# Experts chosen before the second softmax, first tokens transposed between two sums, and a reordered last normalisation

### Which function is being tuned?

```python
x = x + gnn(layernorm(x), adj)             # x: 8 batches x 1024 tokens x 128
x = x + ffn(layernorm(x))                  # z = layernorm(x) below

# gnn: 5 layers of
m = h @ weight[l]; agg = A^T @ m; h = gru_cell(agg, h)

# ffn, on z
logits = mean(z, axis=1) @ Wr + br         # one row of 8 experts per batch
rw = softmax(logits)
scale = where(loads > capacity, capacity / loads, 1.0)
rw = softmax(rw * scale)
top_w, top_i = top_k(rw, 2)
top_w = softmax(top_w)
y = sum_k top_w[k] * (gelu(z @ W1[e_k] + b1[e_k]) @ W2[e_k] + b2[e_k])
out = layer_norm(y + z) * gamma + beta
```

### What was edited?

Four things are done. (1) In the router, the two largest entries are looked for in the scaled first softmax, before the second exponential, and SP reads the first batch's expert numbers directly from that result. (2) The first batch's tokens are loaded during the last pair, transposed on TensorE between the two lanes' sums and split in the first part, into tiles of the first part. (3) The second lane's first statistics are taken after the last state has been added. (4) For the last batch, the normalisation of the batch before is done after the first half's residual and not within the units, and GpSimd's order is adapted.

```diff
@@ first part, SP, last pair
+                        if last:
+                            sp.wait_ge(a_compared, CHUNKS * PAIRS)
+                            sp.wait_ge(x1z_stored, 64)
+                            for i in range(2):
+                                sp.dma_start(z_in[i], batch(z_dram, i)).then_inc(z_in_loaded[i], 16)
@@ first part, TensorE, sums
+                    pe.wait_ge(z_in_loaded[0], 16)
+                    pe.wait_ge(cand_done, S_PAIR * PAIRS)
+                    pe.wait_ge(pre_done, S_PAIR * PAIRS)
                     for lane in range(2):
                         col = (KB + 1) * lane
+                        if lane == 1:
+                            for h in range(2):
+                                for k in range(HK):
+                                    tr = nc.tensor.transpose((ps_hn, ps_in)[h][:, k * P:(k + 1) * P], z_in[0][:, h * HK + k, :], ident[:])
+                                tr.then_inc(zt_done, 1)
@@ first part, ScalarE
                     nc.scalar.activation(warm[:], ones[0:1, 0:1], ACT.Exp)
+                    for h in range(2):
+                        act.wait_ge(zt_done, h + 1)
+                        nc.scalar.activation(zT_hi[:, half(h)], (ps_hn, ps_in)[h][:], ACT.Copy).then_inc(zt_hi_done, 1)
@@ first part, VectorE
                     half_stats(1)
-                    half_stats(2)
                     dve.wait_ge(trans_done, S_PAIR * PAIRS)
                     final_state(PAIRS - 1, 1, 1)
+                    half_stats(2)
                     half_stats(3)
+                    for h in range(2):
+                        dve.wait_ge(zt_hi_done, h + 1)
+                        nc.vector.tensor_tensor(zT_lo[:, half(h)], (ps_hn, ps_in)[h][:], exact(zT_hi[:, half(h)]), ALU.subtract).then_inc(zt_split, 1)
@@ second part, SP
-                sp.wait_ge(dve_step, 14)
-                gather((0, 0))
+                sp.wait_ge(dve_step, 8)
+                first = [sp.value_load(top_i[0:1, k:k + 1], min_val=0, max_val=E - 1) for k in range(TOP_K)]
+                for k in range(TOP_K):
+                    sp.dma_start(w_raw[0][:, k, 0:F], W1[first[k]]).then_inc(w1_loaded[0][k], 16)
...
+                sp.wait_ge(dve_step, 15)
                 gather((0, 1))
@@ second part, GpSimd, end
-                for h in range(2):
-                    whole_half((B // 2 - 1, 0), h)
+                whole_half((B // 2 - 1, 0), 0)
+                n = 2 * (B - 2) + 1
+                deviations((B // 2 - 1, 0), 1)
+                add_beta(LAST_BATCH, 0)
                 add_beta(LAST_BATCH, 1)
-                for h in range(2):
-                    deviations(LAST_BATCH, h, 6 * (B - 1) + 1 + h)
+                deviations(LAST_BATCH, 0, True)
+                pool.wait_ge(out_normed, n + 1)
+                nc.gpsimd.tensor_tensor(res[1][:], res[1][:], gamma_all[:].unsqueeze(1).to_broadcast([P, HK, D]), ALU.mult).then_inc(out_step, 1)
+                deviations(LAST_BATCH, 1, True)
+                pool.wait_ge(out_step, 3 * n + 2)
+                nc.gpsimd.tensor_tensor(res[1][:], res[1][:], x_res[0][:, hblocks(1), :], ALU.add).then_inc(out_step, 1)
@@ second part, TensorE
-                tokens_to_features((0, 0), 0)
                 pe.wait_ge(dve_step, 20)
...
                 first_product((0, 0), 1)
-                tokens_to_features((0, 0), 1)
                 first_product((0, 0), 2)
@@ second part, VectorE, units
-                    if u == 4 and not is_first(bt):
+                    if u == 4 and not is_first(bt) and not last:
                         apply_norm(previous(bt), 1)
@@ second part, VectorE, router
-                step_done(nc.vector.tensor_reduce(logit_max[:, 1:2], rw2[:], AX_X, ALU.max, negate=True), 7)
-                last_z(range(3, 5))
-                dve.wait_ge(act_step, 2)
-                step_done(nc.vector.reciprocal(inv_total[:, 1:2], total[:, 1:2]), 8)
-                step_done(nc.vector.tensor_scalar(rw2[:], e2[:], inv_total[:, 1:2], None, ALU.mult), 9)
-
-                step_done(nc.vector.max(top[:], rw2[:]), 10)
-                step_done(nc.vector.max_index(top_i[:], top[:], rw2[:]), 11)
...
+                step_done(nc.vector.max(top[:], rw2[:]), 7)
+                step_done(nc.vector.max_index(top_i[:], top[:], rw2[:]), 8)
+                step_done(nc.vector.tensor_scalar(neg_top[:, 0:1], top[:, 0:1], -1.0, None, ALU.mult), 9)
+                step_done(nc.vector.tensor_copy(top_f[:], top_i[:]), 10)
                 for k in range(TOP_K):
                     ins = nc.vector.tensor_scalar(onehot[:, k, :], iota_e[:], top_f[:, k:k + 1], None, ALU.is_equal)
-                step_done(ins, 17)
+                step_done(ins, 11)
+                dve.wait_ge(act_step, 3)
+                step_done(nc.vector.reciprocal(inv_total[:, 1:2], total[:, 1:2]), 12)
+                step_done(nc.vector.tensor_scalar(top2[:], top_e[:], inv_total[:, 1:2], None, ALU.mult), 13)
+                step_done(nc.vector.tensor_scalar(neg_top[:, 1:2], top2[:, 0:1], -1.0, None, ALU.mult), 14)
+                dve.wait_ge(pe_step, 4)
+                step_done(nc.vector.tensor_copy(expert_row[:], ps_rows[0:1, 0:C]), 15)
+                last_z(range(3, 5))
+                dve.wait_ge(act_step, 4)
+                step_done(nc.vector.reciprocal(inv_total[:, 2:3], total[:, 2:3]), 16)
+                step_done(nc.vector.tensor_scalar(top_w[:], top_w[:], inv_total[:, 2:3], None, ALU.mult), 17)
...
-                split_tokens((0, 0), 0)
@@ second part, VectorE, end
-                for h in range(2):
-                    add_residual(LAST_BATCH, h, last_res[:, hblocks(h), :])
...
+                add_residual(LAST_BATCH, 0, last_res[:, hblocks(0), :])
+                apply_norm(previous(LAST_BATCH), 1)
+                add_residual(LAST_BATCH, 1, last_res[:, hblocks(1), :])
+                times_gamma(0)
+                times_gamma(1)
+                last_sum(0)
+                last_sum(1)
```

More of the change, by code:

```diff
@@ L69, in build_gnn_ffn @@
         zsum = sb("zsum", [P, B, D])
+        a_raw = sb("a_raw", [P, 2, N])
+        a_mat0 = sb("a_mat0", [P, KB, N], F32R)
+        z_in = [a_raw[:, i].rearrange("p (k d) -> p k d", d=D) for i in range(2)]
+        zT_hi, zT_lo = a_mat0[:, 0, :], a_mat0[:, 1, :]
+        z_in_loaded = [sem(f"z_in_loaded{i}") for i in range(2)]
+        zt_done, zt_hi_done, zt_split = sem("zt_done"), sem("zt_hi_done"), sem("zt_split")
         neg_half = sb("neg_half", [P, KB])
@@ L130, in build_gnn_ffn @@
             sem = sem_in(phase1)
-            a_mat = [sb(f"a_mat{n}", [P, KB, N], F32R) for n in range(2)]
+            a_mat = [a_mat0, sb("a_mat1", [P, KB, N], F32R)]
             a_next = sb("a_next", [P, CHUNKS, N], U8)
-            a_raw = sb("a_raw", [P, 2, N])
             w_cur = [sb(f"w_cur{n}", [P, 2 * G], F32R) for n in range(2)]
@@ L1013, in build_gnn_ffn @@
             w_lo = [sb(f"w_lo{i}", [P, TOP_K, 2 * F], F32R) for i in range(2)]
-            z_in = [sb(f"z_in{i}", [P, KB, D]) for i in range(2)]
             z_res = [sb(f"z_res{i}", [P, KB, D]) for i in range(2)]
             x_res = [sb(f"x_res{i}", [P, KB, D]) for i in range(2)]
-            zT_hi, zT_lo = sb("zT_hi", [P, N], F32R), sb("zT_lo", [P, N], F32R)
             act_out = [sb(f"act_out{i}", [P, HW]) for i in range(4)]
@@ L1030, in build_gnn_ffn @@
             expert_row = sb("expert_row", [1, C], U32)
-            z_in_loaded = [sem(f"z_in_loaded{i}") for i in range(2)]
             z_res_loaded = [sem(f"z_res_loaded{i}") for i in range(2)]
@@ L1038, in build_gnn_ffn @@
             onehot, w_dense = sb("onehot", [B, TOP_K, E]), sb("w_dense", [B, E])
-            top_e, top_w = sb("top_e", [B, TOP_K]), sb("top_w", [B, TOP_K])
+            top_e, top_w, top2 = sb("top_e", [B, TOP_K]), sb("top_w", [B, TOP_K]), sb("top2", [B, TOP_K])
+            neg_top = sb("neg_top", [B, 2])
             w_diag = sb("w_diag", [B, TOP_K, B])
@@ L1054, in build_gnn_ffn @@
             w1_hi_done, w2_hi_done, w1_split, w2_split = (sem(n) for n in ("w1_hi_done", "w2_hi_done", "w1_split", "w2_split"))
-            zt_done, zt_hi_done, zt_split = sem("zt_done"), sem("zt_hi_done"), sem("zt_split")
             l1_done, gelu_done, g_hi_done, g_split = (
@@ L1060, in build_gnn_ffn @@
             out_step, rstd_done, out_normed, x_beta = (sem(n) for n in ("out_step", "rstd_done", "out_normed", "x_beta"))
-            last_out = sem("last_out")
+            last_out, end_step = sem("last_out"), sem("end_step")
             out_stored = [sem(f"out_stored{h}") for h in range(2)]
@@ L1127, in refill @@
                     sp.wait_ge(zt_done, 2 * number(bt) + 2)
-                    sp.dma_start(z_in[parity][:], batch(z_dram, number(bt) + 2)).then_inc(z_in_loaded[parity], 16)
+                    sp.dma_start(z_in[parity], batch(z_dram, number(bt) + 2)).then_inc(z_in_loaded[parity], 16)
                 def store(bt, h):
@@ L1138, in residuals @@
```

(49 more changed lines are left out.)

### What does the profiler show before the change?

The page is one execution under the profiler, slowest core; times in us unless marked ns, Lnnn a source line. Parts: engine busy times, 40 slices in busy tenths (PEclk is TensorE's granted clock), DMA queues, the critical chain, the costliest instruction groups (busy, mean ns, idle before and its releaser), DMA issues. The chain is left out here.

```text
span 862.3 us, 12679 instructions
## 1 busy us (share of the span) xinstructions
PE 798.5 (93%) x3711; PEld 651.0 (75%) x3711; DVE 659.9 (77%) x1388; ACT 461.0 (53%) x729; POOL 291.4 (34%) x298
## 2 busy tenths in 40 slices
PE   4989999999999999999999999999999978887783
PEld 3778888887788888887888888888888867665662
DVE  4978767778976776888777778866666666899897
ACT  2634444486344445863444468544444328988872
POOL 1546000006870000089500002830000043788886
PEclk9999999999999999999999999999999967999997
DMA  9662223222612223225222231221001028464433
GB/s 296 250 186 86 70 89 108 69 92 68 207 67 91 98 78 116 61 91 164 91 88 88 91 109 43 91 68 37 18 18 36 1 73 236 140 182 139 122 89 95
DMA packets 75440, 89.30 MB, mean 104 GB/s; under 512 B 4420, under 2 KB 57110, under 8 KB 75414
## 3 DMA queue, kind: packets, MB, share of 16 engines
q1 hardware_dynamic: 70198, 77.76, 28.4%
q0 software_dynamic: 2880, 10.49, 4.0%
q10 hardware_dynamic: 2336, 0.76, 0.4%
HBM read 74.44 MB, written 14.55 MB: 103 GB/s over the span
## 5 line engine op out<-in xcount | busy, mean ns | idle before, releaser
L423 PE MATMUL ps_agg<-a_mat,nat_hi 128*128 128x512 f32 x608 | 237.8, 391 | 0.0
L423 PE MATMUL ps_agg<-a_mat,nat_lo 128*128 128x512 f32 x608 | 236.7, 389 | 0.0
L423 PEld LDWEIGHTS ps_agg<-a_mat,nat_hi 128*128 128x128 f32 x608 | 114.2, 188 | 23.6
L423 PEld LDWEIGHTS ps_agg<-a_mat,nat_lo 128*128 128x128 f32 x608 | 114.2, 188 | 23.5
L829 DVE SCALAR_TENSOR_TENSOR cand<-ps_hn,bias_hh,cand 128x512 f32<-128x512 f32 x78 | 58.5, 750 | 73.4 <-ACT cand L634 72.9
L665 ACT ACTIVATE hT_hi<-hT 128x512 fp32r<-128x512 f32 x62 | 39.2, 632 | 140.0 <-DVE hT L871 140.0
L333 POOL DMA_DIRECT2D x_dram<-xbuf x6 | 5.6, 940 | 315.0 <-DVE xbuf L795 315.0
L650 ACT ACTIVATE cand<-cand,bias_ih 128x512 f32<-128x512 f32 x78 | 56.6, 725 | 91.4 <-DVE cand L832 91.4
L634 ACT ACTIVATE cand<-ps_r,bias_rz 128x512 f32<-128x512 f32 x78 | 53.7, 688 | 81.0 <-PE ps_r L441 80.1
L879 DVE TENSOR_TENSOR hT_lo<-hT,hT_hi 128x512 fp32r<-128x512 f32 x62 | 45.3, 731 | 43.4 <-ACT hT_hi L665 43.4
L441 PE MATMUL ps_in<-agg_hi,w_cur 128*128 128x512 f32 x160 | 69.5, 434 | 0.0
(11 more groups left out here) (235 smaller groups left out, 1815.4 us busy)
## 6 DMA issues: line engine op xcount, KB each, us to landing
a_raw<-in_adj_dram SPq DMA_DIRECT2D x50, 512.0 KB, 3.4
w_cur<-wc_dram SPq DMA_DIRECT2D x38, 384.0 KB, 3.7
a_next<-in_adj_dram SPq DMA_DIRECT2D x8, 512.0 KB, 9.4
xbuf<-in_x_dram POOLq DMA_DIRECT2D x8, 512.0 KB, 4.6
z_in<-z_dram SPq DMA_DIRECT2D x8, 512.0 KB, 4.3
w_raw<-in_L_ffn_W_dram SPq DMA_DIRECT2D x32, 128.0 KB, 2.3
z_res<-z_dram SPq DMA_DIRECT2D x8, 512.0 KB, 4.6
x_res<-x_dram SPq DMA_DIRECT2D x8, 512.0 KB, 5.8
```

The source lines that it names most:

```text
L423: mm = nc.tensor.matmul(ps_agg[h][:], part[lane][:, k, :], a_mat[lane][:, k, half(h)], start=(k == 0 and part is nat_hi), stop=(k == KB - ...
```

### How long did it take before?

| what | before |
|---|---|
| median of 3 runs (lowest to highest) | 863.22 us (862.91 to 864.37) |
| the profiled execution's own time, its span | 863.95 us, 862.3 us |
| TensorE matmul busy, share of the span | 798.5 us, 93% |
| VectorE busy, share of the span | 659.9 us, 77% |
| ScalarE busy, share of the span | 461.0 us, 53% |
| GpSimd busy, share of the span | 291.4 us, 34% |
| mean granted TensorE clock, share of full speed | 0.98 |

### What did the forecast say?

The prediction took two stretches, between the parts and at the tail, to be bound by chains of small dependent steps; +1.9 - 0.8 - 1.4 = -0.3 us gave 862.9 us, no measurable change, range 861.2 to 864.6 us.

### Did it help?

About level: a run takes 0.40% more time than it did.

The changed kernel took 866.47 us (median of 7 runs, 865.28 to 868.88) beside 863.07 us for the kernel before (862.48 to 864.37, 7 runs): a ratio of 1.0040, 95% interval 1.0027 to 1.0052. It is slower by 3.4 us. The profiled execution took 866.47 us, and its span is 864.9 us, 2.6 us over that of before (862.3 us). The profiles account for these 2.6 us; the rest of the 3.4 us between the medians is in no profile.

The account below looks back on a forecast made before the run.

Parts of the forecast that it names:

- The count of two stretches: Whole program: the change acts only between the parts and at the tail, +1.9 - 0.8 - 1.4 = -0.3 us.
- The eight transposes between the two lanes' sums: End of the first part: TensorE is the limit, so eight transposes add about 1.9 us to the router's chain.
- The router and the first products: After the router: earlier expert numbers, no token splitting and no second four transposes give 0.8 us back in all.
- The tail: Last batch: normalisation behind the first residual stops delaying the last split; 1.5 us gained, less 0.1 for a store.
- the late normalisation's own time: At the tail: the last residual, moved from 853.18 to about 851.7, is limited by this normalisation's 1.95 us.
- the store of the batch before: At the tail: a store now landing among the last two costs 0.1 us of the gain.
- The slow outcome: Transposes cost their full 2.2 us, weights gate first products as before, three late stores collide: 865.2 us; slower, chance 0.12.

### Why was the prediction wrong?

The main cause of the slowdown is not in the work that the change moves but in where it puts a tile. The kernel before with the first lane's adjacency tile and the raw adjacency tile moved to their new places, and no instruction changed, took 865.47 us and not 863.00 us (ratio 1.0035, where the whole change has 1.0040). The change with these tiles padded back to their old remainder by 1,024 bytes took 863.91 us (1.0010, interval 1.0001 to 1.0020). In the first part TensorE is busy 99% of the time, so starts of the first lane's matmuls that lie up to 3.3 ns farther apart (230.0 and not 226.7 ns), with what that delays in the matmuls behind, come out as 2.1 us: from the sixth to the last tanh of the candidate states, which ScalarE takes once in every slot of the first part, the change took 615.04 us and the kernel before 612.93 us.

1. **The count of two stretches.** The prediction said that the change acts in the passage between the parts and at the end, summed only these, and came to -0.3 us. This step failed. It put the first part's loop at nothing without a reason, and never asked what the new place of the two shared tiles does to the loop that reads one of them for 600 us. The term that was left out is the largest net loss of any stretch, +2.1 us.

2. **The eight transposes between the two lanes' sums, forecast at +1.9 us.** The mechanism was right: TensorE is the limit there. The stretch from the last tanh to the reduction of the token sums, from which the router starts, grew by 1.46 us. Without the transposes, and all else as changed, it was 1.33 us shorter (13.43 beside 14.76 us); the other 0.13 us are the new order of the statistics. The transposes held TensorE for 1.74 us, but part of that covers a wait that the new order makes: without them the sums of the second lane started only 0.24 us later than the transposes had, and then ran 3.58 and not 3.41 us.

3. **The router and the first products, forecast at -0.8 us.** The direction was right, the size was -1.15 us. The earlier request for weights gave little by itself: the mixing weights ended 0.34 us earlier against the sums, and the mixing chain, not the weights, leads to the first product. Another 0.25 us came between the mixing weights and the first product, where a split of tokens stood before. The remaining 0.56 us lie behind the first product, where four transposes stood before; no run took these apart.

4. **The tail, forecast at -1.4 us.** Two halves, one right and one wrong. The chain of the last batch did get shorter, by 2.52 us up to VectorE's last sums, which is more than was said. The prediction took 1.95 us as the late normalisation's own time; with the change it took 1.30 us. In the kernel before, the first of its four operations had taken 1.18 us, until 848.74 us, just behind an addition of GpSimd that ended at 848.66, and the others 0.33 us each. But the prediction allowed 0.1 us for the store of the batch before, "that now lands among the last two", and that store took it all back: +2.99 us from the last sums to the end, so +0.47 us in all. GpSimd's last addition reads two tiles while VectorE runs its last eight operations, and takes 3.40 us; the same addition for the half before, beside VectorE's statistics, took 1.27 us. SP issues stores in the order of the program, so the finished last batch waited behind it until 860.66 us. With only that store moved behind the others, the end came 3.95 us behind the last sums instead of 5.78 us, and the kernel took 865.07 us; the other 1.2 us are that store's own late release, behind the long addition.

   The Trainium skill, "SBUF — State Buffer", section "Who interferes with whom", says that a VectorE instruction with two SBUF inputs contends with a GpSimd instruction that reads SBUF. This trace agrees in the duration: the addition's 1.27 us and VectorE's 2.18 us make 3.45 us, and 3.40 us were recorded, with VectorE no longer than the 2.18 us of before.

With the four terms as measured, less the placement, the sum is 1.46 - 1.15 - 2.52 + 2.99 = +0.8 us. The changed kernel with the tiles padded back was 0.9 us slower than the kernel before, which agrees. The slow outcome that the prediction did name, with a chance of 0.12, had the transposes at their full 2.2 us, the weights still gating and the late stores colliding. Of these only the stores came, and they do not make the bulk of the loss.

TensorE's clock is not the cause. Its granted share was 1.00 (2.4 GHz) through the whole stretch between the two tanh marks, before and after. Around TensorE's wait of 2.44 us for the last state it fell to 0.50 (1.2 GHz), for 23.9 us from 697.35 us on before and for 27.3 us from 697.93 us on with the change; but the padded kernel, with 23.9 us at 0.50, has the same 14.76 us to the reduction and 139.32 us from there to the next-to-last second product.

What stays open is why the remainder of the address matters. The tiles that TensorE loads as weights in these matmuls begin at remainder 576 of 1,024 as well, so the address itself, its distance from the weights' address, or what other engines access meanwhile may decide. Shifts of 64 and 128 bytes gave 614.92 and 616.06 us for the stretch beside 612.93 us. No run changed the remainder of the weights' tiles.

### What carries over to other kernels?

When a change allocates, resizes or reorders tiles, compare the pitch of matmuls, the time from one start to the next, that it does not touch; here up to 1.5% on half of the aggregation matmuls was the largest net loss, 2.1 us, and padding gave it back. Work put ahead of a step on the engine that sets the end costs its time less what it hides in a wait that is really there in the trace, here 1.3 of 1.7 us. Where one queue issues stores in program order, a half-finished one must not stand ahead of the last ones, above all when the addition that it waits for runs beside VectorE's operations on two tiles.

### What did the runs show of the hardware?

TensorE's matmuls of 128x512 with rounded float32 operands started 226.7 ns apart with the moving tile at remainder 576 of 1,024 bytes, up to 230.0 ns apart with 64 bytes more, and up to 232.7 ns apart with 128 bytes more (3.40, 3.45 and 3.49 us over 15 intervals), with the same instructions in the same order. All three are at the full granted clock, 1.00 in that stretch in all of these traces. At remainder 576 the stretch took 612.93 and 612.86 us in two kernels with the tile in two regions, at 640 it took 614.91 to 615.04 us in five traces, and at 704 it took 616.06 us in one.

GpSimd's addition of 128x512 elements took 1.27 us beside VectorE's statistics and 3.40 us beside VectorE's operations on two tiles, in the changed kernel and in each of its three variants, while VectorE's took 2.18 or 2.19 us, as before. VectorE was at work on two tiles when that addition began (from 856.65 us, and the addition from 856.81). Where GpSimd's addition had begun first, it kept its 1.27 us and VectorE was held: a split that takes 0.68 us elsewhere took 1.09 us from 844.82 us on, beside an addition from 844.09 to 845.36 us in the kernel before.
